# Weighted values of two groups of four heads added up in one half of a PSUM bank

**Trace summary.** How to read it: one execution, slowest core, us unless ns; L and a number is a source line. 1 busy time by engine, 2 the same in 40 slices (tenths; PEclk the granted TensorE clock), 3 DMA queues, 4 the chain that set the end, 5 groups by cost and what they waited for, 6 DMA issues and landing times.

```text
span 379.9 us, 8947 instructions
## 1 busy us (share of the span) xinstructions
PE 346.4 (91%) x3200; PEld 250.6 (66%) x3200; DVE 270.2 (71%) x742; ACT 206.0 (54%) x442; POOL 200.6 (53%) x304
## 2 busy tenths in 40 slices
PE   1759989999999999999999999999999989997594
PEld 0423556676777787677876788678867867865454
DVE  2127588686898789888787778777788785566751
ACT  1321247688767645676467645864576557643020
POOL 5935031564870889079525992185704830955313
PEclk9999999999999999999999999999999999999789
DMA  3265144463344742494315422644044204105060
GB/s 92 83 201 155 59 126 144 142 205 117 94 127 129 159 145 60 138 172 126 112 47 127 129 89 93 150 91 117 17 133 96 43 14 94 23 18 110 2 125 16
DMA packets 31325, 39.13 MB, mean 103 GB/s; under 512 B 2832, under 2 KB 28592, under 8 KB 28848
## 3 DMA queue, kind: packets, MB, share of 16 engines
q1 hardware_dynamic: 31280, 38.55, 37.9%
HBM read 30.89 MB, written 7.47 MB: 101 GB/s over the span
## 4 chain that ended last, share of the span: by engine, by line
PE 77%; DVE 8%; DMA 5%; SPq 3%; ACT 2%; issue 2%; POOL 2%; POOLq 0%; ACTq 0%
PE bank L737 13%; PE bank L717 12%; PE bank L704 8%; PE bank L805 7%; PE bank L806 6%; PE bank L814 6%; PE bank L701 5%; DMA k_stack<-part_scr 5%; PE bank L695 4%; PE bank L775 3%; PE bank L756 2%; PE bank L743 2%; SPq L444 2%; PE bank L758 1%; PE bank L765 1%
## 5 line engine op out<-in xcount | busy, mean ns | idle before, releaser
L859 DVE TENSOR_REDUCE row_max<-bank 128x2 f32<-128x512 f32 (+1 forms) x224 | 149.3, 686 | 46.4 <-PE bank L704 27.4
L627 ACT ACTIVATE probs<-bank 128x512 f32<-128x512 f32 x224 | 128.6, 596 | 54.7 <-PE bank L717 44.7
L717 PE MATMUL bank<-q_stack,k_stack 73*128 73x256 bf16 (+1 forms) x512 | 80.5, 259 | 0.4 <-ACT probs L627 0.3
L541 POOL TENSOR_SCALAR_AFFINE_SELECT probs<-probs 128x256 f32<-128x256 f32 (+1 forms) x96 | 44.7, 482 | 35.7 <-ACT probs L627 35.2
L737 PE MATMUL bank<-probs,v_ext 128*32 128x256 f32 (+1 forms) x1024 | 61.7, 358 | 0.0
L555 POOL TENSOR_TENSOR f_h<-f_h,comb 128x256 f32<-128x256 f32 x64 | 45.3, 725 | 22.1 <-DMA comb<-c_scr 11.3
L704 PE MATMUL bank<-k_stack,q_stack 72*128 72x256 bf16 x256 | 50.1, 290 | 5.4 <-DMA k_stack<-part_scr 4.0
L717 PEld LDWEIGHTS bank<-q_stack,k_stack 73*128 73x128 bf16 x512 | 42.3, 98 | 14.9 <-ACT probs L627 5.7
L396 POOL TENSOR_TENSOR rest<-proj,part 128x512 f32<-128x512 f32 x14 | 16.2, 1157 | 59.9 <-ACT part L604 59.9
L805 PE MATMUL bank<-xn2T,w_pairs_sb 128*128 128x256 f32 x128 | 40.7, 400 | 2.3 <-DVE f_h L946 1.4
L737 PEld LDWEIGHTS bank<-probs,v_ext 128*32 128x32 f32 x1024 | 26.7, 109 | 23.2 <-issue 8.9
(11 more groups left out here) (103 smaller groups left out, 431.0 us busy)
## 6 DMA issues: line engine op xcount, KB each, us to landing
q_stack<-part_scr SPq DMA_DIRECT2D x48, 192.0 KB
k_stack<-part_scr SPq DMA_DIRECT2D x48, 192.0 KB
comb<-c_scr SPq DMA_DIRECT2D x16, 512.0 KB, 6.9
part_scr<-part SPq DMA_DIRECT2D x48, 128.0 KB, 3.2
x_in<-in_x SPq DMA_DIRECT2D x8, 128.0 KB, 2.8
w_pairs_sb<-in_w_pairs SPq DMA_DIRECT2D x1, 1024.0 KB, 7.0
out<-y_out SPq DMA_DIRECT2D x8, 128.0 KB, 2.4
ctx_in<-in_ctxT SPq DMA_DIRECT2D x8, 64.0 KB, 3.5
```

Of the source, the lines that this page charges most:

```text
L541: nc.gpsimd.affine_select(out=p, in_=p, compare_op=ALU.is_ge, fill=0.0, base=0, pattern=[[0, nh], [1, 128]], channel_multiplier=-1).then_i ...
L627: nc.scalar.activation(probs[:, seq % NP, :], exp_bank[s % 2][:, :], ACT.Exp).then_inc(exp_done, 1)
L717: last = pe.matmul(ps[:, n, :], k_stack[0:STACK + 1, b % SLOTS, kind, h, kt * 128:(kt + 1) * 128], q_stack[0:STACK + 1, b % SLOTS, kind, h ...
L859: nc.vector.tensor_reduce(row_max[:, kind, qt, h0:h0 + nh], max_bank[k % 2][:, :].rearrange("p (h k) -> p h k", h=nh), AX.X, ALU.max).then ...
```

**Old kernel.**

| | before |
|---|---|
| median of 3 executions | 382.51 us (382.36 to 383.38) |
| the profiled execution | 381.71 us, its span 379.9 us |
| TensorE busy, matmuls | 346.4 us, 91% of the span |
| VectorE busy | 270.2 us, 71% |
| ScalarE busy | 206.0 us, 54% |
| GpSimd busy | 200.6 us, 53% |
| granted TensorE clock, mean | 0.991 |

**Reference program.**

```python
att = jnp.where(causal[None, None], att, -jnp.inf)
y = jnp.einsum('bhqk,bhkd->bhqd', jax.nn.softmax(att, axis=-1), v)
...
attc = jnp.einsum('bhqd,bhkd->bhqk', qc, kc) * scale
y = y + jnp.einsum('bhqk,bhkd->bhqd', jax.nn.softmax(attc, axis=-1), vc)
y = y.transpose(0, 2, 1, 3).reshape(x.shape[0], T, C)
return y @ Wp + bp
```

**Patch.** The heads of a group are every second one of eight heads (0, 2, 4, 6 and 1, 3, 5, 7, and so on). A group of odd heads reads its weights 16 columns earlier in the array of values, so that its values and sums come out 16 partitions further down in each strip, with zeros above them, and it is accumulated onto the same half of the bank as the even group before it. The bank then holds all 16 heads of one kind, and is copied, transposed and divided once for each kind; the addition of the two kinds is one step for a batch instead of two. The orders of all five engines are new; of the diff only the head and the tail of TensorE's order are shown.

```diff
@@ -43,13 +45,19 @@
 NX = 3
 
 
+def first_head(g):
+
+    return 8 * (g // 2) + g % 2
+
+
+
 S2_CHUNKS = []
 S2_GROUP = []
 for g in range(H // 4):
-    S2_CHUNKS += [(CROSS, kt, 4 * g + hp, 2, 0) for kt in range(NQ) for hp in (0, 2)]
+    S2_CHUNKS += [(CROSS, kt, first_head(g) + 2 * hp, 2, 0) for kt in range(NQ) for hp in (0, 2)]
     S2_GROUP += [g] * 4
 for g in range(H // 4):
-    S2_CHUNKS += [(SELF, 0, 4 * g, 2, 0), (SELF, 0, 4 * g + 2, 2, 0), (SELF, 1, 4 * g, 4, 128)]
+    S2_CHUNKS += [(SELF, 0, first_head(g), 2, 0), (SELF, 0, first_head(g) + 4, 2, 0), (SELF, 1, first_head(g), 4, 128)]
     S2_GROUP += [H // 4 + g] * 3
 NC2 = len(S2_CHUNKS)
 CROSS_C2 = 4 * (H // 4)
@@ -71,172 +79,170 @@
 
 ORDERS = {
     'pe': '''
-        xnT:0 proj:0 proj:0:1 vproj:0 xnT:1 proj:1 proj:1:1 max:0 max:0:1 max:0:2 max:0:3 max:0:4 max:0:5 max:0:6
-        max:0:7 max:0:8 vproj:1 max:0:9 max:0:10 xnT:2 max:0:11 max:0:12 proj:2 max:0:13 max:0:14 max:0:15 proj:2:1
-        max:0:16 max:0:17 shift:0 max:0:18 max:0:19 max:0:20 max:0:21 max:0:22 max:0:23 exp:0 exp:0:1 max:0:24 exp:0:2
-        max:0:25 exp:0:3 max:0:26 exp:0:4 max:0:27 exp:0:5 max:1 exp:0:6 max:1:1 pv:0 max:1:2 exp:0:7 exp:0:8 max:1:3
-        exp:0:9 max:1:4 shift:0:1 exp:0:10 max:1:5 exp:0:11 max:1:6 pv:0:1 max:1:7 exp:0:12 max:1:8 exp:0:13 pv:0:2
...
+        xnT:0 proj:0 proj:0:1 vproj:0 xnT:1 proj:1 proj:1:1 vproj:1 max:0 max:0:1 max:0:2 max:0:3 max:0:4 max:0:5
+        max:0:6 max:0:7 max:0:8 max:0:9 xnT:2 max:0:10 max:0:11 proj:2 max:0:12 max:0:13 max:0:14 proj:2:1 max:0:15
+        max:0:16 max:0:17 shift:0 max:0:18 max:0:19 max:0:20 max:0:21 max:0:22 exp:0 max:0:23 exp:0:1 max:0:24 exp:0:2
+        max:0:25 exp:0:3 max:0:26 exp:0:4 max:0:27 exp:0:5 exp:0:6 max:1 max:1:1 pv:0 max:1:2 exp:0:7 exp:0:8 max:1:3
+        shift:0:1 max:1:4 exp:0:9 exp:0:10 max:1:5 exp:0:11 max:1:6 exp:0:12 max:1:7 pv:0:1 max:1:8 max:1:9 exp:0:13
+        pv:0:2 max:1:10 exp:0:14 exp:0:15 max:1:11 exp:0:16 max:1:12 max:1:13 exp:0:17 exp:0:18 max:1:14 pv:0:3
...
-        exp:7:13 gu:5:5 wp:6 exp:7:14 exp:7:15 pv:7:2 exp:7:16 gu:5:6 exp:7:17 pv:7:3 exp:7:18 gu:5:7 xn2T:6 exp:7:19
-        exp:7:20 down:5 logits:6 exp:7:21 down:5:1 y:7:1 down:5:2 exp:7:22 down:5:3 down:5:4 down:5:5 exp:7:23
-        exp:7:24 pv:7:4 exp:7:25 down:5:6 down:5:7 exp:7:26 gu:6 pv:7:5 exp:7:27 gu:6:1 combT:6 pv:7:6 y:7:2 pv:7:7
-        gu:6:2 y:7:3 gu:6:3 yT:7 wp:7 gu:6:4 gu:6:5 gu:6:6 gu:6:7 xn2T:7 logits:7 down:6 down:6:1 down:6:2 down:6:3
-        down:6:4 down:6:5 down:6:6 combT:7 down:6:7 gu:7 gu:7:1 gu:7:2 gu:7:3 gu:7:4 gu:7:5 gu:7:6 gu:7:7 down:7
-        down:7:1 down:7:2 down:7:3 down:7:4 down:7:5 down:7:6 down:7:7''',
...
+        exp:7:17 gu:5:4 exp:7:18 gu:5:5 exp:7:19 pv:7:3 exp:7:20 exp:7:21 gu:5:6 gu:5:7 xn2T:6 exp:7:22 exp:7:23
+        logits:6 pv:7:4 exp:7:24 y:7 exp:7:25 down:5 down:5:1 down:5:2 down:5:3 exp:7:26 pv:7:5 exp:7:27 down:5:4
+        pv:7:6 down:5:5 combT:6 pv:7:7 down:5:6 down:5:7 y:7:1 gu:6 gu:6:1 yT:7 gu:6:2 gu:6:3 wp:7 gu:6:4 gu:6:5
+        gu:6:6 gu:6:7 xn2T:7 logits:7 down:6 down:6:1 down:6:2 down:6:3 down:6:4 down:6:5 down:6:6 down:6:7 combT:7
+        gu:7 gu:7:1 gu:7:2 gu:7:3 gu:7:4 gu:7:5 gu:7:6 gu:7:7 down:7 down:7:1 down:7:2 down:7:3 down:7:4 down:7:5
+        down:7:6 down:7:7''',
...
@@ -304,7 +310,7 @@
         shiftT = sb("shiftT", [H, 2, T], BF16)
         probs = sb("probs", [128, NP, 512])
         y_raw = sb("y_raw", [128, 2, 512])
-        recip = sb("recip", [128, 16])
+        recip = sb("recip", [128, NQ * H])
         y_self = sb("y_self", [128, NQ, C])
         y = sb("y", [128, NQ, C])
         yT = sb("yT", [C, T])
@@ -541,11 +547,10 @@
                 nc.gpsimd.affine_select(out=p, in_=p, compare_op=ALU.is_ge, fill=0.0, base=0,
                                         pattern=[[0, nh], [1, 128]], channel_multiplier=-1).then_inc(mask_done, 1)
 
-            def add_kinds(b, half):
-                misc_evacuated(pool, "y", b, half)
-                misc_evacuated(pool, "y", b, 2 + half)
-                at = y[:, :, half * (C // 2):(half + 1) * (C // 2)]
-                nc.gpsimd.tensor_tensor(at, at, y_self[:, :, half * (C // 2):(half + 1) * (C // 2)], ALU.add).then_inc(y_added, 1)
+            def add_kinds(b):
+                misc_evacuated(pool, "y", b, CROSS)
+                misc_evacuated(pool, "y", b, SELF)
+                nc.gpsimd.tensor_tensor(y[:, :, :], y[:, :, :], y_self[:, :, :], ALU.add).then_inc(y_added, 1)
 
             def combine(b, j):
                 pool.wait_ge(gu_free, b * GU_USES + j + 1)
@@ -574,7 +579,7 @@
                 elif what == "mask":
                     mask(b, n)
                 elif what == "yadd":
-                    add_kinds(b, n)
+                    add_kinds(b)
                 elif what == "rstd2":
                     ge(pool, xn2_done, b)
                     rstd(mean2, rstd2, b, stats2_done, rstd2_step, rstd2_done)
@@ -626,11 +631,10 @@
                     act.wait_ge(pv_done, b0 * 8 + S2_GROUP[s0] + 1)
                 nc.scalar.activation(probs[:, seq % NP, :], exp_bank[s % 2][:, :], ACT.Exp).then_inc(exp_done, 1)
 
-            def evacuate_pv(b, p):
-                act.wait_ge(pv_done, b * 8 + 2 * p + 2)
-                if 4 * b + p >= 2:
-                    misc_filled(act, "y", (4 * b + p - 2) // 4, (p - 2) % 4)
-                nc.scalar.activation(y_raw[:, p % 2, :], pv_bank[:, :], ACT.Copy).then_inc(pv_copied, 1)
+            def evacuate_pv(b, kind):
+                act.wait_ge(pv_done, b * 8 + 4 * kind + 4)
+                misc_filled(act, "y", b - 1, kind)
+                nc.scalar.activation(y_raw[:, kind, :], pv_bank[:, :], ACT.Copy).then_inc(pv_copied, 1)
 
             def transposed_y(b):
                 misc_filled(act, "yT", b)
@@ -713,7 +717,7 @@
                 ge(pe, exp_done, b * NC2 + s - 1)
                 ps = exp_bank[s % 2][:, :].rearrange("p (h q) -> p h q", h=nh)
                 for n in range(nh):
-                    h = h0 + n
+                    h = h0 + 2 * n
                     last = pe.matmul(ps[:, n, :], k_stack[0:STACK + 1, b % SLOTS, kind, h, kt * 128:(kt + 1) * 128],
                                      q_stack[0:STACK + 1, b % SLOTS, kind, h, q0:T], start=n == 0, stop=n == nh - 1)
                 last.then_inc(exp_scores, 1)
@@ -725,17 +729,20 @@
                     misc_evacuated(pe, "vproj", b)
                 if kind == SELF:
                     pe.wait_ge(mask_done, b * SELF_C2 + 3 * g4 + 3)
-                if g % 2 == 0:
-                    ge(pe, pv_copied, b * 4 + g // 2)
-                col = (g % 2) * T
+                if g4 == 0:
+                    ge(pe, pv_copied, b * 2 + kind)
+                col = g4 // 2 * T
                 for kt in range(NQ):
                     for n in range(4):
-                        chunk, at = [(c, h0) for c, (kd, k_, h0, nh, q0) in enumerate(S2_CHUNKS)
-                                     if kd == kind and k_ == kt and h0 <= 4 * g4 + n < h0 + nh][0]
+                        h = first_head(g4) + 2 * n
+                        chunk, h1 = [(c, h1) for c, (kd, k_, h1, nh, q0) in enumerate(S2_CHUNKS)
+                                     if kd == kind and k_ == kt and h in range(h1, h1 + 2 * nh, 2)][0]
                         nh, q0 = S2_CHUNKS[chunk][3:]
-                        p = probs[:, (b * NC2 + chunk) % NP, :].rearrange("p (h q) -> p h q", h=nh)[:, 4 * g4 + n - at, :]
-                        last = pe.matmul(pv_bank[32 * n:32 * n + VW, col + q0:col + T], v_ext[:, b % 2, kind, kt, 4 * g4 + n, :], p,
-                                         start=kt == 0, stop=kt == NQ - 1, tile_position=(0, 32 * n))
+                        p = probs[:, (b * NC2 + chunk) % NP, :].rearrange("p (h q) -> p h q", h=nh)[:, (h - h1) // 2, :]
+                        at = h * VW - VW // 2 * (g4 % 2)
+                        last = pe.matmul(pv_bank[32 * n:32 * n + VW, col + q0:col + T],
+                                         v_ext[:, b % 2, kind, kt].rearrange("p h v -> p (h v)")[:, at:at + VW], p,
+                                         start=g4 % 2 == 0 and kt == 0, stop=g4 % 2 == 1 and kt == NQ - 1, tile_position=(0, 32 * n))
                 last.then_inc(pv_done, 1)
 
             def transposes(src):
@@ -769,13 +776,13 @@
                     for m in range(NQ):
                         last = pe.transpose(misc[0:H, m * 128:(m + 1) * 128], row_max[:, n, m, :], ident[:, :])
                 elif what == "y":
-                    pe.wait_ge(pv_copied, b * 4 + n + 1)
+                    pe.wait_ge(pv_copied, b * 2 + n + 1)
                     for qt in range(NQ):
-                        for g in range(2):
-                            last = pe.transpose(misc[:, (qt * 2 + g) * 128:(qt * 2 + g + 1) * 128],
-                                                y_raw[:, n % 2, g * T + qt * 128:g * T + (qt + 1) * 128], ident[:, :])
+                        for p in range(2):
```

(115 more changed lines are left out.)

200 lines of the change are left out of this document (54 added, 146 removed).

**Predicted.** The prediction took TensorE to set the pace from 60 to 300 us and a chain of the last batch to rule after 340 us. It summed -9.8 + 0.4 + 0.5 = -8.9 us, 382.5 to 373.6 us, between 370.5 and 378.5 us.

**After the run.** The edit saved 3.1% of the run time.

The changed kernel takes 370.31 us, the median of 4 executions (369.6 to 372.51), against 382.53 us for the kernel before, measured beside it (382.36 to 383.38). The ratio is 0.9686, with a 95% interval of 0.9643 to 0.9729: 12.2 us less.

What follows compares the result with a forecast made beforehand.

Steps and rivals of the forecast that it cites:

- TensorE is what is waited for, and 64 transpositions fewer take 9.8 us from it: TensorE, nearly all before 340 us: 64 instead of 128 transposes at 0.154 us each, 9.8 us less.
- ScalarE, VectorE and GpSimd have idle time, so their relief counts as nothing: Off the path: ScalarE loses 16 copies (9.5 us), VectorE and GpSimd run half as many, wider steps; counted as nothing.
- The new orders cost 0.5 us: Orders laid out anew on every engine: 0.5 us added for places where VectorE or ScalarE comes late.
- The saved time comes back in full, wherever the steps stand: Unstated in the sum: TensorE's 9.8 us, all but 0.3 us before 340 us, counted whole as kernel time.
- The wider merge and addition cost 0.4 us in the last batch: Last batch's chain: merge from 292 to about 416 ns, addition from 456 to at most 912 ns, about +0.4 us.
- The rival, waits that eat the gain and make the kernel slower at 387 us,: TensorE's queue outruns VectorE's maxima and ScalarE's exponentials: 9.8 us return as waits, 0.6 us more per batch; chance of slower 0.04.

**Why the prediction was right in its direction and short by a quarter.**

The prediction was 8.9 us less, 373.6 us; 12.2 us less was measured (382.53 to 370.31 us, ratio 0.9686). The main cause of the measured outcome is the work that is no longer done. With all of it returned in the new orders (transpositions and copies made twice, merges and additions in halves) the kernel took 380.43 us, so it is worth 10.1 us: 5.3 us for the transpositions returned alone, 3.3 us for the work of the other engines returned alone, and 1.5 us more when both are returned. The remaining 2 us belong to the new orders. But the orders are needed for the rest too: with the new layout in the old orders the kernel took 382.46 us, no gain, and with its transpositions made twice 389.13 us, 6.2 us more than the kernel before, which makes just as many. Placed in the old orders the new layout costs about what its halved transpositions give.

- *TensorE is what is waited for, and 64 transpositions fewer take 9.8 us from it.* The direction held, the size did not. The term was the busy time, 19.67 us for 128, and the busy time of a group runs on when the next work has already started. From the first of four transpositions to the start of the next matmul it is 0.44 us, 0.11 us each, so 7.0 us is what 64 take. Made twice in the changed kernel, they cost 5.3 us. The Trainium skill, page "Perfetto Trace Analysis", section "Identifying the Most-Contended Engine", says that matmul busy time is not a good measure of how close a kernel is to its roofline, because matmuls are pipelined. By that rule, the trace agrees: from 180 to 240 us TensorE was busy for 60.00 of 60 us before, for 59.89 us with the new layout in the old orders, and for 59.84 us after the change, so the busy time doesn't tell the three apart.
- *ScalarE, VectorE and GpSimd have idle time, so their relief counts as nothing.* This step failed. With the second copy, the split merge and the split addition returned to the changed kernel it took 373.63 us, 3.3 us more. ScalarE is idle for 46% of the span, yet in that run TensorE waited 1.3 us for its copies, and in the changed kernel not at all. That the rest is lost as the next exponential or reduction in the list starts later is argued, not shown.
- *The new orders cost 0.5 us.* This step failed in its sign. They gain about 2 us with the old work returned. One step is worth that much alone, the value projection of batch 1, placed ahead of the first maximum, where TensorE waits for a load: moved in the old orders, it gained 2.2 us (382.46 to 380.26 us). A reader of the first 30 us of TensorE's order and of the chain would have found it in the diff.
- *The saved time comes back in full, wherever the steps stand.* This was the silent step of the sum. In the new orders it held for 5.3 of the 7.0 us; in the old orders it would have failed. With the new layout in the old orders the waits of TensorE's weight loads for VectorE's maxima and ScalarE's exponentials are 26.0 us, against 20.7 us before and 16.7 us in the changed kernel. By 300 us 5.7 us of transpositions had been left out there, and TensorE was 1.7 us ahead: 4.0 us were lost to waits. Then a stretch of lower clock (a mean of 0.66 from 305 to 310 us) took the 1.7 us. These waits come with the new places of the steps and not from TensorE having too little to do: with the transpositions made twice at these places they are 26.0 us again, and the kernel takes 6.7 us more (382.46 to 389.13 us).
- *The wider merge and addition cost 0.4 us in the last batch.* By durations right: addition 724 instead of 456 ns and product 425 instead of 292 ns, together 0.4 us. The reciprocal, 352 instead of 251 ns, was left out; with it the sum is 0.5 us.
- *The rival, waits that eat the gain and make the kernel slower at 387 us,* did not come. Its mechanism is real, though: waits are what the layout meets in the old orders, where it ends even and not slower.

That the sum came within 3.3 us is in part luck. Its largest term was 4.5 us too large (9.8 us, against 5.3 us when the transpositions were made twice). That hid more than half of what was left out: 3.3 us of the other engines, 1.5 us of both kinds of work together, and 2.5 us of the orders, which gained 2 us and did not cost 0.5 us.

Three things stay open: which of the other engines' parts returned the 3.3 us (they were only returned together), why both kinds of work cost 1.5 us more together than alone, and whether the waits in the old orders come from the places that the transpositions left or from the later copies, merges and additions. For the lower clock there only a bound is known, up to 3.4 us in the profiled execution. A direct attempt, with less work of TensorE in the kernel before at one half of the places, freed only 1.9 us and gained 1.5 us in one half and 0.4 us in the other, too little to tell.

**What to carry to other kernels.**

Where several engines work through fixed lists and hand over through double buffers, price a change of layout together with its order: here the new layout cost in waits what it saved when it was put into the old list, and 10 us of saved work came through in a new one. Return the work with the layout held fixed to learn what the work is worth, and keep the work in the new layout to learn what the move costs. Take the cost of small matmuls from start to start of what follows, not from the busy time, and give an engine's relief a price when the saturated engine takes turns with it, however idle it looks. In the list of the saturated engine look first for work whose inputs are there and that could stand in a wait for a load; that one move was worth 2.2 us here.

**What was not expected of the hardware.**

- Four transpositions of 128x128 in fp32 take 0.44 us from first start to the next matmul's start, and eight in a row show 16.7 us busy for 128 where four in a row show 19.7 us for 128: the difference, 3.0 us over 16 blocks fewer, is 0.19 us for each block's end.
- After a matmul of bf16 ones, 32 rows and 512 columns, the next one starts 0.32 us later, against 0.22 us between the start of a 512-column mask matmul of 128 rows (line 695) and that of its successor in the same order (133.03 to 133.25 us).
- With the new layout in the old orders the granted clock dropped to a mean of 0.66 in the 5 us after TensorE had been busy for 3.24 of 5 us, though the clock was full until then and TensorE was busy for all of the 5 us of the drop. The same kernel was busy for 3.44 of 5 us from 65 to 70 us and kept the full clock, so what sets off the drop is not shown.
